# Tensor-engine side tasks run whole in the chunks without products, 71 expert tiles in place of 72, and the last sums split 4 and 4

### What is the reference?

```python
xn = layernorm(x)
s = causal_attention_rope_rmsnorm(xn)            # 16 heads of 8, then @ w_out.T
x = x + s * silu(ternary_linear(xn))
xn = layernorm(x)
s = causal_attention(xn)                         # 16 heads of 8, then @ Wo.T + bo
x = x + s * silu(moe(xn))                        # softmax router, top 2 of 8 experts
# moe, for each expert e:  y = (h[:, I:] * silu(h[:, :I])) @ w2[e].T,  h = x @ w1[e].T,  I = 256
```

### What was edited?

Each task of TensorE now stands whole in one chunk, and the first chunk of the work between the layers is 19 in place of 16, with all tasks at distances that are multiples of 4, so that each falls into a chunk without products. What reads a task on VectorE, the stores of its result and the router's steps are placed anew. The last expert tile, which no token can need, is left out: the last run of the loop is written out with 11 steps in place of 12. Of the last eight sums VectorE makes 0, 1, 3, 5 and TensorE 2, 4, 6, 7; before they were 0, 2, 6 and 1, 3, 4, 5, 7.

```diff
@@ -1033,8 +1033,8 @@
 PRODUCTS_AT = {n: [s for s in range(NB * GS) if last_chunk(s) + LAG == n] for n in range(CHUNKS_ALL + LAG + 1)}
 MASKED_STEPS = [s for s in range(NB * GS) if diagonals(s % STEPS)]
 MASKS_AT = {n: [s for s in MASKED_STEPS if last_chunk(s) == n] for n in range(CHUNKS_ALL)}
-OPENS_MIDDLE = 16
-PROJECT_AT, TURN_AT, QUERY_AT, KEY_AT, VALUE_AT = (0, 4), (9, 25), (13, 29), (17, 33), (21, 37, 41)
+OPENS_MIDDLE = 19
+PROJECT_AT, TURN_AT, QUERY_AT, KEY_AT, VALUE_AT = (0, 4), (12, 28), (16, 32), (20, 36), (24, 40, 44)
 VALUE_TILES = (range(0, 3), range(3, 6), range(6, 8))
 ADDED_AT, STATS_AT, POW_AT, NEWTON_AT, NORMED_AT = (2, 6), (3, 8), (4, 9), (5, 10), (7, 12)
 MIDDLE_TASKS = 2 * 5 + 1
@@ -1057,8 +1057,8 @@
 
 
 ROUTER = 5 * GC
-SOFTMAX_AT, GROWN_AT, FIRST_AT, SECOND_AT, COUNT_AT = ROUTER + 12, ROUTER + 13, ROUTER + 15, ROUTER + 17, ROUTER + 22
-SUMMED_AT, EXPERTS_AT, ROWS_AT = ROUTER + 24, ROUTER + 27, ROUTER + 31
+SOFTMAX_AT, GROWN_AT, FIRST_AT, SECOND_AT, COUNT_AT = ROUTER + 18, ROUTER + 19, ROUTER + 20, ROUTER + 22, ROUTER + 27
+SUMMED_AT, EXPERTS_AT, ROWS_AT = ROUTER + 28, ROUTER + 30, ROUTER + 32
 FIRST_SENT = 5 * HG + 3
 ROW_BUFS = 8
 ROWS_OF = {m: range(NT * (m - FIRST_SENT) // (NG - 1 - FIRST_SENT), NT * (m + 1 - FIRST_SENT) // (NG - 1 - FIRST_SENT))
@@ -1067,6 +1067,7 @@
 
 RUN, QUAD, XBUFS, HID = 12, 4, 3, I // P
 Y_ROWS = TOPK * NT
+USED_TILES = TOPK * NT + E - 1
 assert SLOT_TILES % RUN == 0 and RUN % (QUAD * XBUFS) == 0
 
 
@@ -1121,13 +1122,18 @@
             if beside is not None:
                 beside(j)
             step(j, j % RUN, range(0, min(j, late) + 1))
-        with eng.Fori(2, SLOT_TILES // RUN) as r:
+        whole = SLOT_TILES // RUN - 1
+        with eng.Fori(2, whole) as r:
             for j in range(RUN):
                 step(r * RUN + j, j, range(late + 1))
                 if within is not None:
                     within(r, j)
+        for j in range(RUN - 1):
+            step(whole * RUN + j, j, range(late + 1))
+            if within is not None:
+                within(whole, j)
         for j in range(late):
-            step(SLOT_TILES + j, j, range(j + 1, late + 1))
+            step(USED_TILES + j, (USED_TILES + j) % RUN, range(j + 1, late + 1))
 
     def load_rows(self, sp, n, i):
 
@@ -1171,8 +1177,8 @@
                 self.load_rows(sp, r * (QUAD * XBUFS) + i * QUAD, i)
         y_v = self.env["y_dram"].rearrange("(p r) c -> p (r c)", p=P)
         for i in range(QUAD):
-            sp.wait_ge(self.y_sent[i], 16 * SLOT_TILES // QUAD)
-        sp.wait_ge(self.up_copied, SLOT_TILES)
+            sp.wait_ge(self.y_sent[i], 16 * len(range(i, USED_TILES, QUAD)))
+        sp.wait_ge(self.up_copied, USED_TILES)
         for c in range(B * HALVES):
             sp.dma_start(self.y_of(c), y_v[:, c * TOPK * CH:(c + 1) * TOPK * CH]).then_inc(self.y_loaded[c], 16)
         out_v = self.out.rearrange("(t p) c -> p t c", p=P)
@@ -1333,9 +1339,9 @@
         pe.wait_ge(wo_loaded, 32)
         for c in range(B * HALVES):
             if c == 2:
-                pe.wait_ge(self.xsT_ready, SLOT_TILES + 2)
-                pe.wait_ge(self.act_done, SLOT_TILES + 2)
-                pe.wait_ge(self.y_ready, SLOT_TILES + 2)
+                pe.wait_ge(self.xsT_ready, USED_TILES + 2)
+                pe.wait_ge(self.act_done, USED_TILES + 2)
+                pe.wait_ge(self.y_ready, USED_TILES + 2)
             for i in range(CT):
                 ins = nc.tensor.matmul(self.o_bank(c)[:, i * P:(i + 1) * P], self.ctx_all[:, (c * CT + i) * P:(c * CT + i + 1) * P],
                                        t["w_o"][:], start=True, stop=True)
@@ -1349,7 +1355,7 @@
             ins.then_inc(self.summed_ps, 1)
 
 
-DVE_SUMS, PE_SUMS = (0, 2, 6), (1, 3, 4, 5, 7)
+DVE_SUMS, PE_SUMS = (0, 1, 3, 5), (2, 4, 6, 7)
 CTXN = (SLOT_TILES // RUN - 2) * 8
 assert CTXN * P == B * T
 
@@ -1606,7 +1612,7 @@
                 c, at = middle(n)
                 if c is not None:
                     for u in range(HALVES):
-                        if at == KEY_AT[u] + 3:
+                        if at == KEY_AT[u] + 2:
                             store_half(c, u)
                 if bb == 0 and off % 12 == 6:
                     b = off // 12
@@ -1807,14 +1813,14 @@
                             refine_root(c, u)
                         if at == NORMED_AT[u]:
                             normalise(c, u)
-                        if at == TURN_AT[u] + 2:
+                        if at == TURN_AT[u] + 1:
                             keep_turned(c, u)
-                        if at == QUERY_AT[u] + 2:
+                        if at == QUERY_AT[u] + 1:
                             split(c, 0, u)
-                        if at == KEY_AT[u] + 2:
+                        if at == KEY_AT[u] + 1:
                             split(c, 1, u)
                     for u in range(len(VALUE_TILES)):
-                        if at == VALUE_AT[u] + 2:
+                        if at == VALUE_AT[u] + 1:
                             keep_values(c, u)
                 if n == SOFTMAX_AT:
                     dve.wait_ge(middle_read, COUNTED)
@@ -1913,18 +1919,12 @@
                                            start=True, stop=True)
                 return ins
 
-            def run_task(c, name, made, u, k):
-
-
-                if k == 0:
-                    pe.wait_ge(middle_read, task(c, name, u))
-                if made in (project, turn):
-                    made(c, u, 2 * k)
-                    ins = made(c, u, 2 * k + 1)
-                else:
-                    ins = made(c, u, k)
-                if k == 1:
-                    ins.then_inc(middle_ps, 1)
+            def run_task(c, name, made, u):
+
+                pe.wait_ge(middle_read, task(c, name, u))
+                for i in range(CT if made in (project, turn) else 2):
+                    ins = made(c, u, i)
+                ins.then_inc(middle_ps, 1)
 
             def middle_tasks(n):
                 c, at = middle(n)
@@ -1934,19 +1934,17 @@
                     pe.wait_ge(env["second_loaded"], 16 * 6)
                     pe.wait_ge(env["second_ordered"], 1)
                 for u in range(HALVES):
-                    for k in range(2):
-                        if at == PROJECT_AT[u] + k:
-                            run_task(c, "project", project, u, k)
-                        if at == TURN_AT[u] + k:
-                            run_task(c, "turn", turn, u, k)
-                        if at == QUERY_AT[u] + k:
-                            run_task(c, "query", query, u, k)
-                        if at == KEY_AT[u] + k:
-                            run_task(c, "key", key, u, k)
+                    if at == PROJECT_AT[u]:
+                        run_task(c, "project", project, u)
+                    if at == TURN_AT[u]:
+                        run_task(c, "turn", turn, u)
+                    if at == QUERY_AT[u]:
+                        run_task(c, "query", query, u)
+                    if at == KEY_AT[u]:
+                        run_task(c, "key", key, u)
                 for u in range(len(VALUE_TILES)):
-                    for k in range(2):
-                        if at == VALUE_AT[u] + k:
-                            run_task(c, "value", value, u, k)
+                    if at == VALUE_AT[u]:
+                        run_task(c, "value", value, u)
 
             for n in range(CHUNKS_ALL + LAG):
                 if n < CHUNKS_ALL:
```

### Where does the old version spend its time?

How to read it: one execution, slowest core, us unless ns; L and a number is a source line. 1 busy time by engine, 2 the same in 40 slices (tenths; PEclk the granted TensorE clock), 3 DMA queues, 4 the chain that set the end, 5 groups by cost and what they waited for, 6 DMA issues and landing times.

```text
span 801.6 us, 17394 instructions
## 1 busy us (share of the span) xinstructions
PE 702.4 (88%) x6212; PEld 355.1 (44%) x6212; DVE 327.9 (41%) x921; ACT 637.1 (79%) x689; POOL 371.3 (46%) x548
## 2 busy tenths in 40 slices
PE   4888399889998999999999998888988885999985
PEld 2555133334333333433443333333333365999981
DVE  4897300025224423432252256321140054577765
ACT  2454599999999999999999999999999943555532
POOL 3655323334234332432443233887888534466640
PEclk9999699999999999999999999999999999899997
DMA  7243433353435245334523313343553029232326
GB/s 187 106 182 134 177 113 114 138 170 95 145 119 156 82 134 173 132 108 133 175 61 113 120 62 112 106 151 117 159 186 96 22 76 260 72 86 77 97 98 236
DMA packets 67308, 101.75 MB, mean 127 GB/s; under 512 B 10249, under 2 KB 40970, under 8 KB 67096
## 3 DMA queue, kind: packets, MB, share of 16 engines
q1 hardware_dynamic: 61600, 91.61, 36.4%
q0 software_dynamic: 4352, 8.53, 3.2%
q10 hardware_dynamic: 1272, 0.53, 0.3%
HBM read 58.93 MB, written 42.22 MB: 126 GB/s over the span
## 4 chain that ended last, share of the span: by engine, by line
PE 41%; ACT 29%; issue 9%; DMA 4%; DVE 2%; SPq 1%; POOL 1%; POOLq 0%; DVEq 0%; ACTq 0%
ACT probs_a L1662 28%; PE psum L1883 14%; PE psum L1866 9%; PE psum L1319 7%; PE psum L1327 3%; DMA xs_a<-slots 2%; PE psum L1891 1%; PE psum L1912 1%; PE psum L1901 1%; DMA y<-y_a,xs_a 1%; PE psum L1905 1%; PE psum L1310 1%; DMA den_a<-ctx 1%; PE psum L1897 1%; SPq L1590 1%
## 5 line engine op out<-in xcount | busy, mean ns | idle before, releaser
L1662 ACT ACTIVATE probs_a<-psum 128x1536 f32<-128x1536 f32 x384 | 524.9, 1565 | 24.9 <-PE psum L1866 24.8
L1479 POOL TENSOR_SCALAR_AFFINE_SELECT probs_a<-probs_a 128x512 f32<-128x512 f32 (+1 forms) x320 | 169.1, 553 | 281.3 <-ACT probs_a L1662 281.2
L1866 PE MATMUL psum<-q_op,k_op 32*128 32x512 f32 (+3 forms) x1536 | 187.2, 411 | 51.4 <-ACT probs_a L1662 39.6
L1883 PE MATMUL psum<-probs_a,v_hi 128*32 128x512 f32 (+3 forms) x2048 | 225.1, 523 | 0.8 <-ACT probs_a L1662 0.6
L1866 PEld LDWEIGHTS psum<-q_op,k_op 32*128 32x128 f32 x1536 | 94.5, 184 | 217.8 <-ACT probs_a L1662 167.9
L1692 DVE COPY ctx_out_a<-psum 128x512 f32<-128x512 f32 x32 | 22.1, 691 | 246.5 <-PE psum L1883 246.5
L1194 POOL DMA_INDIRECT y<-y_a,xs_a x72 | 73.0, 1013 | 57.4 <-ACT y_a L1224 29.1
L1883 PE MATMUL psum<-probs_a,v_lo 128*32 128x512 f32 (+3 forms) x1024 | 89.7, 445 | 1.1 <-POOL probs_a L1479 0.4
L1319 PE MATMUL psum<-xsT_a,w_up_a 128*128 128x128 f32 x576 | 81.5, 286 | 2.1 <-ACT xsT_a L1211 1.5
L1319 PEld LDWEIGHTS psum<-xsT_a,w_up_a 128*128 128x128 f32 x576 | 72.5, 198 | 5.6 <-ACT xsT_a L1211 2.0
L1883 PEld LDWEIGHTS psum<-probs_a,v_hi 128*32 128x32 f32 x2048 | 47.3, 108 | 56.5 <-issue 36.3
(11 more groups left out here) (191 smaller groups left out, 621.6 us busy)
## 6 DMA issues: line engine op xcount, KB each, us to landing
q_op<-q_parts SPq DMA_DIRECT2D x64, 256.0 KB
k_op<-k_parts SPq DMA_DIRECT2D x128, 128.0 KB
slots<-empty_row SPq DMA_DIRECT2D x12, 396.0 KB, 3.3
xs_a<-slots SPq DMA_DIRECT2D x18, 264.0 KB, 3.0
ctx<-ctx_out_a SPq DMA_DIRECT2D x128, 36.0 KB
q_parts<-parts_q_f SPq DMA_DIRECT2D x8, 512.0 KB, 3.4
k_parts<-parts_k_f SPq DMA_DIRECT2D x8, 512.0 KB, 2.7
q_parts<-parts_q_a SPq DMA_DIRECT2D x16, 256.0 KB, 3.2
```

The costliest lines, as they stand in the source:

```text
L1479: ins = nc.gpsimd.affine_select(out=v, in_=v, compare_op=ALU.is_ge, fill=0.0, base=0, pattern=[[0, n], [1, P]], channel_multiplier=-1)
L1662: nc.scalar.activation(probs[:, at:at + EXP_BANKS], ps_s[n % SBUFS], ACT.Exp, scale=scale[n // (B * GC)]).then_inc(exp_done, 1)
L1866: ins = nc.tensor.matmul(ps_s[n % SBUFS][:, i, col:col + w], head(k_op[(bb * HG + g) % OPS], j, kt * P, P), head(q_op[(bb * HG + g) % OPS] ...
L1883: ins = nc.tensor.matmul(ps_o[32 * j:32 * j + 32, q0 - half * CH:q0 - half * CH + w], v[:, kt, j, :], probs[:, (G * s + j) % SLOTS, col:co ...
```

### What were the times without the change?

| what | us |
|---|---|
| median of 3 runs (lowest, highest) | 803.81 (802.09, 804.97) |
| profiled execution, its own time | 803.36 |
| its span | 801.6 |
| PE busy | 702.4 (88%) |
| ACT busy | 637.1 (79%) |
| DVE busy | 327.9 (41%) |
| POOL busy | 371.3 (46%) |
| L1662 ACT exponential, 384 chunks, busy | 524.9 |
| idle before L1662 that ended with PE's L1866 (scores) | 24.8 |
| mean granted TensorE clock, share of full | 0.977 |

### Did it help?

The kernel now needs 2.9% less time.

The changed kernel takes 779.02 us (median of 4 runs, 777.49 to 781.25), the kernel before 803.36 us (4 runs, 802.09 to 804.97). The ratio is 0.971, 95% interval 0.9678 to 0.9741: 24 us faster, where 12 were forecast and the range ended at 788. The profiled execution of the changed kernel took 780.04 us, its span is 778.3 us.

A forecast was written before the change was run, and what follows sets the result against it. TensorE and ScalarE were taken to bound the time together between the layers. From 803.8 us, 10 for standing still, 1.5 for the tile and 0.3 for the sums were subtracted, giving 792.0 us, between 788.0 and 798.0.

The forecast's parts named there:

- the chunk without products fills the hole: Between the layers: a task put whole into the chunk without a product fills the hole where TensorE waits for an exponential.
- 10 of 13 us of standing still go: Between the layers: of TensorE's 13.0 us in 40 waits for an exponential, about 10 us go.
- The 3 us kept back for stretches in which ScalarE is the limit: Between the layers: remaining waits stay, around turns and in one stretch of four chunks per batch without a task.
- the work doesn't shrink: Between the layers: four chunks cost TensorE nearly the same with the task whole; only standing still can be won.
- the tile and the sums bring 1.8 us: Expert stage and end: the tile left out saves about 1.5 us, the new split of the last sums 0.3 us.
- the pace of 1.53 us a tile: Expert stage: stores of neighbouring tiles start 1.53 us apart, so leaving one out saves about 1.5 us.
- the 0.3 us put down for the sums: At the end: VectorE makes sum 1 during its 2.10 us wait, at one more addition of 0.69 us; 0.3 us won.
- the tasks cost 36 us over the 16 groups: Between the layers: tasks cost about 2.24 us a group, 18.33 us against 16.09 without, some 36 us over 16 groups.
- the router's later and closer steps cost nothing: Router's steps between the layers: standing closer together and later, they were counted as nothing, or up to 1 us lost.
- The way to the other side: Between the layers: whole tasks delay scores, starving ScalarE 0.33 us for each of 44 tasks; 14.5 us more, 816.5; slower: 0.03.

### Why was the prediction wrong?

The forecast was 792.0 us, between 788.0 and 798.0; measured were 779.02 us against 803.36 us before.

The main cause lies between the layers, where 16 groups of 12 chunks took 289.97 us before and 268.57 us after. With that part of the change alone the kernel took 782.29 us. What went is TensorE's standing still, by estimate 22 us of it, and not the 10 us of the forecast. Two more kernels part the change into its two halves, the place of a task and its being whole. The table has the 16 groups of all four. Each kind of block is counted from its start to the start of what follows, and the last column is an estimate of TensorE's waiting in them: what product blocks took over 1.00 us each, and pairs of score blocks over 0.665 us each, about the shortest in these traces. The sums leave out up to 1 us at the ends of the groups.

| tasks | kernel, us | 16 groups | products | scores | tasks | waiting |
|---|---|---|---|---|---|---|
| in pieces, behind products (before) | 803.36 | 289.97 | 157.6 | 83.6 | 48.4 | 23.8 |
| whole, behind products | 791.78 | 280.57 | 143.7 | 97.1 | 39.5 | 23.2 |
| in pieces, in chunks without products | 788.28 | 277.00 | 143.6 | 84.4 | 48.0 | 2.5 |
| whole, in chunks without products (after) | 779.02 | 268.57 | 143.7 | 84.0 | 40.0 | 1.7 |

The kernel before has all the tiles and the old sums; the other three have one tile less and the new sums.

- **That the chunk without products fills the hole: right.** The forecast said that two late chunks starve ScalarE, and that TensorE then comes too early to the next one and waits for an exponential. With the tasks kept whole but moved one chunk on, into chunks with a product, the waiting is 23 us, and in chunks without products it is 2 us, whole or in pieces.
- **That 10 of 13 us of standing still go: this step failed.** The forecast took the trace's list of waits for exponentials, 13.0 us, for all of TensorE's standing still. It leaves out short waits, waits for other engines and, as far as the comparison of equal blocks tells, waiting inside busy rows. TensorE's busy share alone shows 15.9 us idle in the 16 groups before and 1.2 after, 1.5 of the 15.9 being two waits of value tasks for VectorE. With the pairs of score blocks that took up to 2.19 us where 0.67 is enough, it is about 24 us before. The 3 us kept back for stretches in which ScalarE is the limit were nearly right: in the changed kernel four pairs of score blocks without a task take 1.09 to 1.11 us each, 1.7 us of waiting in all.
- **That the work doesn't shrink: right in the sum, by two effects that the forecast did not have.** Without the estimated waiting the groups hold 266.2 us of work before and 266.9 after, beside 0.9 us for the last value task, which moved behind the groups. First, each visit to a task costs time beside its products: a query or key task takes 1.06 us whole and twice 0.63 us in pieces, the output projection 1.09 and twice 0.64, a value task of three tiles 0.89, and 0.66 plus 0.43 in pieces. Over all tasks 7.6 us are gone by that. Second, a task between two blocks of scores pulls them apart: together they took 0.67 us, alone 0.43 each, so 0.2 us more for each of 44 tasks, about 9 us. The chunks of a query task show both: without the wait they hold 5.80 us before and 5.78 after.
- **What being whole is worth.** In the same chunks it is 8.4 us of the groups (277.00 and 268.57) or, behind products, 9.4 us (289.97 and 280.57), and the place is worth 12.0 to 13.0 us. A whole task behind products keeps the score blocks together, but there the waiting stays.
- **That the tile and the sums bring 1.8 us: at the edge.** With these two parts alone the kernel took 799.52 us against 802.41, 1.8 to 4.7 us less by the interval. The two parts were not parted from each other. From the last context copy to the load of y the two profiles with 72 tiles took 131.07 and 128.03 us, and the four with 71 tiles between 126.88 and 128.00, so the pace of 1.53 us a tile fits but isn't proved. VectorE's wait in its second gating was 2.10 us and is 2.00 us, so the 0.3 us put down for the sums are not shown.
- **That the tasks cost 36 us over the 16 groups: somewhat too much.** That took the one group of 18.33 us for all; the mean group took 18.12 us, and against 16.09 us without tasks this is 32.5 us. The sum does not use it.
- **That the router's later and closer steps cost nothing: right.** The eleven groups that hold them took 176.16 us before and 176.24 after.
- **The way to the other side** was that a whole task starves ScalarE once more. ScalarE's idle time before exponentials fell from 24.8 to 1.9 us in the shown waits. A whole query task behind scores, in a chunk that has no product, is 0.43 + 1.06 us, close to the 1.34 us of a chunk's exponential.

What a visit's 0.2 us is made of was not measured. The trace lists scores (32*128), products (128*32) and tasks (128*128) with three different shapes. The Trainium skill, "TensorEngine Tiling (Array Packing)", section "Key Properties", says that changing the tiling mode, not just the tile, drains TensorE. The 0.2 us of the visits fit that, and so do the 0.2 us that two blocks of scores cost more apart than together. The turns, which are 128*128 too, take twice 0.37 us in pieces, and whole 0.59 us behind products but 0.58 to 0.72 us between scores, so a visit to them costs 0.15 us in the one place and 0.02 to 0.16 in the other. Why it is less was not tried.

### What carries over to other kernels?

Where a side task is cut into pieces to be spread over a tight pipeline, read from the trace what a visit costs beside its work: the time from the start of a piece to the start of what follows, for two sizes of piece, gives it. Count too what the task stands between, since two blocks of one kind can cost more apart than together. Then try place and wholeness each alone; here they were worth 12 to 13 and 8 to 9 us of the groups. Count an engine's standing still not only from the list of waits: take its busy share of the stretch, and then each kind of block, start to start, against the shortest of its kind. Here the three gave 13, 16 and about 24 us.

### What did the hardware show that was not expected?

- A visit of TensorE to a 128*128 task between scores of shape 32*128 and products of shape 128*32 costs 0.2 us beside the products, in any of the places tried: the query task took 1.06 us whole, behind scores or behind a product, and 0.63 us a piece. For transposes it was 0.02 to 0.16 us.
- Two blocks of scores took 0.67 us together and 0.43 us each where something of another shape stood between them.
- TensorE's waiting can hide in rows that look busy: pairs of score blocks took 1.06 us and more with no wait marked, where the shortest took 0.66.
- Two profiles of kernels whose expert stages have the same instructions differed there by 3.0 us (131.07 and 128.03 us), twice the pace of a tile. One profile of each kernel can't price a tile.
